# Expert numbers of five groups loaded at once on PE, second-bias products between the next group's first products, table in sections

**Trace summary.** How to read it: one execution, slowest core, us unless ns; L and a number is a source line. 1 busy time by engine, 2 the same in 40 slices (tenths; PEclk the granted TensorE clock), 3 DMA queues, 4 the chain that set the end, 5 groups by cost and what they waited for, 6 DMA issues and landing times.

```text
span 1166.9 us, 26687 instructions
## 1 busy us (share of the span) xinstructions
PE 801.7 (69%) x6926; PEld 634.7 (54%) x6927; DVE 821.5 (70%) x2811; ACT 564.8 (48%) x1004; POOL 532.2 (46%) x504
## 2 busy tenths in 40 slices
PE   3276776466999999924656665667573198888886
PEld 2265665363666666613555664556462066666664
DVE  6898888844888888834678777778655076666674
ACT  3356554203666666606766665665641044444442
POOL 0017666761777776741002231331133545656655
PEclk9778777657999999966887777876965599999998
DMA  9723342145443343325211330420011953333331
GB/s 290 241 83 124 135 147 83 51 143 133 96 90 82 89 91 85 69 91 199 108 73 49 135 111 37 146 74 5 34 39 39 307 122 92 88 92 85 92 85 35
DMA packets 157961, 121.69 MB, mean 104 GB/s; under 512 B 105344, under 2 KB 121614, under 8 KB 157896
## 3 DMA queue, kind: packets, MB, share of 16 engines
q1 hardware_dynamic: 139528, 83.26, 25.7%
q0 software_dynamic: 17216, 35.46, 9.0%
q10 hardware_dynamic: 1152, 2.23, 0.5%
HBM read 61.23 MB, written 47.04 MB: 93 GB/s over the span
## 4 chain that ended last, share of the span: by engine, by line
PE 42%; issue 15%; DVE 12%; ACT 7%; POOL 6%; DMA 3%; SPq 1%; ACTq 1%; DVEq 0%; POOLq 0%
PE ps L919 6%; PE ps L938 5%; PE ps L921 5%; PE ps L920 5%; PE ps L939 5%; PE ps L940 5%; POOL slots L536 4%; PE ps L1000 3%; PE ps L930 3%; PE ps L989 2%; DVE stage L1413 2%; PE ps L825 2%; ACT stage L736 1%; ACT eb L692 1%; DVE stage L1389 1%
## 5 line engine op out<-in xcount | busy, mean ns | idle before, releaser
L692 ACT ACTIVATE eb<-ps,cw 128x256 f32<-128x256 f32 (+1 forms) x392 | 205.8, 557 | 210.6 <-PE ps L921 192.5
L1342 DVE TENSOR_TENSOR adjF<-eb,adjI 128x512 f16<-128x512 f32 x274 | 191.7, 700 | 36.9 <-ACT adjI L696 28.8
L938 PE MATMUL ps<-wx,adjI 128*128 x1096 | 199.3, 220 | 0.7 <-DVE adjF L1342 0.6
L940 PE MATMUL ps<-wx,adjF 128*128 x1096 | 198.3, 219 | 0.0
L939 PE MATMUL ps<-wx,adjI 128*128 x1096 | 198.2, 219 | 0.0
L1341 DVE CAST adjI<-eb 128x512 f16<-128x512 f32 x235 | 109.1, 464 | 106.1 <-ACT eb L692 103.0
L919 PE MATMUL ps<-rows,wx 128*128 128x256 f16 (+1 forms) x392 | 126.5, 323 | 67.1 <-DMA rows<-slots 33.7
L989 PE MATMUL ps<-cw,stage 128*128 128x128 f32 x256 | 56.6, 360 | 120.4 <-DVE stage L1413 120.0
L938 PEld LDWEIGHTS ps<-wx,adjI 128*128 128x128 f16 x1096 | 107.2, 98 | 36.4 <-issue 22.1
L920 PE MATMUL ps<-rows,wx 128*128 128x256 f16 (+1 forms) x392 | 125.9, 321 | 0.0
L921 PE MATMUL ps<-rows,wx 128*128 128x256 f16 (+1 forms) x392 | 125.7, 321 | 0.0
(11 more groups left out here) (199 smaller groups left out, 1831.1 us busy)
## 6 DMA issues: line engine op xcount, KB each, us to landing
adjI<-in_adj_dram SPq DMA_DIRECT2D x32, 1024.0 KB, 5.4
eb<-ys SPq DMA_DIRECT2D x32, 256.0 KB, 5.0
adjI<-slots SPq DMA_DIRECT2D x59, 130.0 KB
slots<-padr POOLq DMA_DIRECT2D x16, 272.0 KB, 5.6
stage<-in_L_ffn_W_dram SPq DMA_DIRECT2D x3, 1024.0 KB, 9.1
slots<-padr SPq DMA_DIRECT2D x9, 288.0 KB, 2.5
slots<-padr ACTq DMA_DIRECT2D x8, 272.0 KB
rows<-slots SPq DMA_TRANSPOSE x98
```

The lines of the kernel that those rows point to most:

```text
L692: last = nc.scalar.activation(place(l, hbuf(q), c), place(l, bank(q), c), ACT.Gelu, bias=bias, scale=1.0 / WS)
L938: nc.tensor.matmul(o, hhi[k][:, at:at + P], weight(l, e, own, 1, 0), start=False, stop=False)
L940: last = nc.tensor.matmul(o, hlo[k][:, at:at + P], weight(l, e, own, 1, 0), start=False, stop=(c == 3 and h == g // P - 1))
L1342: nc.vector.tensor_tensor(lo, hbuf(q), hi, ALU.subtract).then_inc(S["lo"], 1)
```

**Starting point.**

| | before |
|---|---|
| median of 3 runs | 1170.28 us |
| the profiled execution's own time | 1168.62 us |
| its span | 1166.9 us |
| PE busy | 801.7 us (69%) |
| VectorE (DVE) busy | 821.5 us (70%) |
| ScalarE (ACT) busy | 564.8 us (48%) |
| GpSimd (POOL) busy | 532.2 us (46%) |
| PE busy from 400 to 490 us (first expert layer) | 88.75 of 90 us |
| PE busy from 990 to 1060 us (second expert layer) | 58.48 of 70 us |

**Computes.**

```python
# first expert layer: 8 experts, 2 per token, hidden width 512
h = gelu(einsum('end,edh->enh', xe, W1) + b1[:, None, :])
y = einsum('enh,ehd->end', h, W2) + b2[:, None, :]
out = (weights[:, :, None] * sel).sum(axis=1)
# second expert layer: 8 experts, 2 per token, hidden width 256
h = gelu(einsum('td,edh->teh', xf, W1) + b1[None])
y = einsum('teh,ehd->ted', h, W2) + b2[None]
out = einsum('ted,te->td', y, mf)
```

**Modification.** Four things change in the expert stages:

- PE loads the expert numbers of several groups with one call into one set of registers: of six groups before the first, of five groups at the head of each turn of the loop (5 registers for l = 0, 10 for l = 1), of two in the tail. No other body loads any.
- The second-bias products of group n stand behind the first of the three products of each chunk of the next group's first bank. For l = 1 the two of them are therefore apart.
- For l = 1, ScalarE writes the high half of the first chunk itself by a second gelu, as it did for l = 0, and VectorE casts only the second chunk of that bank.
- The table lies in sections (starts, then expert numbers as pairs, then padding addresses), copied by three instructions in place of one.

```diff
@@ chosen @@
-            eng.load(own, tab[l][0:1, bass.ds(n * 4 + 1, 1 + l)])
+            eng.load(own, tab[l][0:1, bass.ds(n * 2 + QN, 1 + l)])
@@ ScalarE, hidden @@
                         for c, e, own in chunks(l, m, es):
                             bias = bx[l][:, bass.ds(e * NC[l] + own, 1)]
+                            first = bias if c == 0 else first
...
-                        if l == 0 and m == 0:
+                        if m == 0:
                             wait_alone(act, (S["y"], n - 1))
-                            nc.scalar.activation(hhi[k4 % 2][:, 0:N], bank(q), ACT.Gelu, bias=bias, scale=1.0 / WS).then_inc(S["hi"], 1)
+                            nc.scalar.activation(hhi[k4 % 2][:, 0:GS[l]], bank(q)[:, 0:GS[l]], ACT.Gelu, bias=first, scale=1.0 / WS
+                                                 ).then_inc(S["hi"], 1)
@@ PE, experts @@
-                def up(n, k4, m, es):
+                def up(n, k4, m, es, between=None):
...
                         nc.tensor.matmul(o, wh, xg[k4][:, 0:g], start=True, stop=False)
+                        if between:
+                            between(s)
                         nc.tensor.matmul(o, wh, xg[k4][:, g:2 * g], start=False, stop=False)
...
+                def second_bias(n, k4, es):
+
+                    def one(s):
+                        if s == 0:
+                            wait(pe, S["yr"], n - 1)
+                        b2 = b2w[l][:, bass.ds(es[s] * D, D)].rearrange("p (o d) -> p o d", o=1).to_broadcast([33, g // P, D])
+                        nc.tensor.matmul(v3(bank(4 + k4 % 2)[:, 0:g], D), ones33[:, :], b2, start=(s == 0), stop=False)
+
+                    return one
...
-                        wait(pe, S["yr"], n - 1)
-                        for s, e in enumerate(es):
-                            b2 = b2w[l][:, bass.ds(e * D, D)].rearrange("p (o d) -> p o d", o=1).to_broadcast([33, g // P, D])
-                            nc.tensor.matmul(v3(bank(4 + k)[:, 0:g], D), ones33[:, :], b2, start=(s == 0), stop=False)
...
+                def look_up(n, count):
+
+                    wide = 1 + l
+                    eng_ap = tab[l][0:1, bass.ds(n * 2 + QN, 2 * count)].rearrange("p (q k) -> p q k", k=2)[:, :, 0:wide]
+                    pe.load(regs[0:wide * count], eng_ap)
+                    own = [pe.snap(r, min_val=0, max_val=E - 1 - l) for r in regs[0:wide * count]]
+                    known["from"], known["es"] = n, [[own[wide * q + s] + s for s in range(wide)] for q in range(count)]
...
-                def body(n, k4):
-                    now = of(n, k4, not isinstance(n, int) and k4 == 1)
-                    then = of(n + 1, (k4 + 1) % 4, True)
+                def body(n, k4, d):
+                    now, then = of(d), of(d + 1)
+                    bias = second_bias(n, k4, now)
                     for m in range(BANKS[l]):
-                        up(n + 1, (k4 + 1) % 4, m, then)
+                        up(n + 1, (k4 + 1) % 4, m, then, bias if m == 0 else None)
                         down(n, k4, m, now)
...
+                with pe.Fori(1, 1 + turns) as i:
+                    look_up(4 * i + 1, 5)
+                    for d in range(4):
+                        body(4 * i + 1 + d, (1 + d) % 4, d)
@@ VectorE, table @@
-                nc.vector.tensor_copy(tab[l][:, :].rearrange("p (q k) -> p k q", k=4), b[0:1, 0:4 * QN].rearrange("p (k q) -> p k q", k=4)
-                                      ).then_inc(R[l]["tab"], 1)
+                nc.vector.tensor_copy(tab[l][:, 0:QN], b[0:1, 0:QN])
+                nc.vector.tensor_copy(tab[l][:, QN:3 * QN].rearrange("p (q k) -> p k q", k=2),
+                                      b[0:1, QN:3 * QN].rearrange("p (k q) -> p k q", k=2))
+                nc.vector.tensor_copy(tab[l][:, 3 * QN:4 * QN], b[0:1, 3 * QN:4 * QN]).then_inc(R[l]["tab"], 1)
@@ VectorE, hidden @@
-                    if l == 0 and m == 0:
+                    if m == 0:
                         dve.wait_ge(S["hi"], n + 1)
+                        if l == 1:
+                            ch(nc.vector.tensor_copy(hi[:, GS[1]:N], hbuf(q)[:, GS[1]:N]))
                     else:
                         dve.wait_ge(S["gelu"], BANKS[l] * n + m + 1)
-                        if m == 0:
-                            wait(dve, S["y"], n - 1)
                         ch(nc.vector.tensor_copy(hi, hbuf(q)))
```

More of the change, by code:

```diff
@@ L325, in pad_dma @@
             if e < NE[l]:
-                at = eng.value_load(tab[l][0:1, 4 * e + 3:4 * e + 4], min_val=0, max_val=NE[l] * CAP)
+                at = eng.value_load(tab[l][0:1, 3 * QN + e:3 * QN + e + 1], min_val=0, max_val=NE[l] * CAP)
             return eng.dma_start(slots[l][bass.ds(at, GS[l]), :].rearrange("(p h) r -> p (h r)", p=P),
@@ L433, in fetch @@
                 wait_alone(sp, (S["up"], BANKS[l] * (n - 3)))
-                at = sp.value_load(tab[l][0:1, bass.ds(n * 4, 1)], min_val=0, max_val=NE[l] * CAP)
+                at = sp.value_load(tab[l][0:1, bass.ds(n, 1)], min_val=0, max_val=NE[l] * CAP)
                 sp.dma_start_transpose(xg[k][:, 0:2 * GS[l]].rearrange("p (c s) -> p c s", c=2),
@@ L913, in up @@
                     wait(pe, S["gelu"], BANKS[l] * n + m - 3)
-                    if l == 0 and m == 0:
-                        wait(pe, S["hi"], n)
-                    for c, e, own in chunks(l, m, es):
+                    if m == 0:
+                        wait(pe, S["hi"], n - l)
+                    for s, (c, e, own) in enumerate(chunks(l, m, es)):
                         wh, wl = weight(l, e, own, 0, 0), weight(l, e, own, 0, 1)
@@ L922, in up @@
                     last.then_inc(S["up"], 1)
+                def second_bias(n, k4, es):
[5 more added lines that the diff above has]
+                    return one
                 def down(n, k4, m, es):
                     k = k4 % 2
+                    pe.wait_ge(S["lo"], BANKS[l] * n + m + 1)
                     if m == 0:
-                        wait(pe, S["yr"], n - 1)
-                        for s, e in enumerate(es):
-                            b2 = b2w[l][:, bass.ds(e * D, D)].rearrange("p (o d) -> p o d", o=1).to_broadcast([33, g // P, D])
-                            nc.tensor.matmul(v3(bank(4 + k)[:, 0:g], D), ones33[:, :], b2, start=(s == 0), stop=False)
-                    pe.wait_ge(S["lo"], BANKS[l] * n + m + 1)
-                    if l == 0 and m == 0:
                         pe.wait_ge(S["hi"], n + 1)
@@ L948, in experts @@
                 pe.wait_ge(s_q, 2)
-                regs = [[pe.alloc_register(f"expert{l}_{k}{s}") for s in range(1 + l)] for k in range(2)]
+                regs = [pe.alloc_register(f"expert{l}_{k}") for k in range(6 * (1 + l))]
                 known = {}
[L952 to L957, removed]
+                def look_up(n, count):
[4 more added lines that the diff above has]
+                    known["from"], known["es"] = n, [[own[wide * q + s] + s for s in range(wide)] for q in range(count)]
@@ L958, in experts, with of @@
+                def of(d):
+                    return known["es"][d]
+                look_up(0, 6)
                 for m in range(BANKS[l]):
-                    up(0, 0, m, es)
-                def body(n, k4):
-                    now = of(n, k4, not isinstance(n, int) and k4 == 1)
-                    then = of(n + 1, (k4 + 1) % 4, True)
+                    up(0, 0, m, of(0))
+                def body(n, k4, d):
+                    now, then = of(d), of(d + 1)
+                    bias = second_bias(n, k4, now)
@@ L964, in body @@
                     for m in range(BANKS[l]):
-                        up(n + 1, (k4 + 1) % 4, m, then)
+                        up(n + 1, (k4 + 1) % 4, m, then, bias if m == 0 else None)
                         down(n, k4, m, now)
-                groups(pe, l, body)
-                es = of(NQS[l] - 1, (NQS[l] - 1) % 4, True)
+                for n in range(5):
+                    body(n, n % 4, n)
+                turns = (NQS[l] - 7) // 4
+                with pe.Fori(1, 1 + turns) as i:
+                    look_up(4 * i + 1, 5)
+                    for d in range(4):
+                        body(4 * i + 1 + d, (1 + d) % 4, d)
@@ L970, in experts @@
+                n = NQS[l] - 1
+                look_up(n - 1, 2)
+                body(n - 1, (n - 1) % 4, 0)
+                bias = second_bias(n, n % 4, of(1))
+                for s in range(1 + l):
+                    bias(s)
                 for m in range(BANKS[l]):
-                    down(NQS[l] - 1, (NQS[l] - 1) % 4, m, es)
+                    down(n, n % 4, m, of(1))
             experts(0)
```

**Forecast.** PE was taken to set the pace in both expert layers. First-layer loads, cancelling second-layer loads and added pauses summed to +5 to +18 us, taken as +12 us: 1182 us, range 1160 to 1192 us.

**After the run.** New time over old: 1.0634, so slower.

The changed kernel takes 1245.33 us (median of 4 runs, 1237.74 to 1251.19) against 1168.93 us for the kernel before: ratio 1.0634, 95% interval 1.059 to 1.0678. It is slower by 76 us where 13 us was forecast, and the time lies far outside the range of 1160 to 1192 us.

A forecast was written before the change was run, and what follows sets the result against it.

The forecast's parts named there:

- +5 to +6 us in the first expert layer: Head of each first-layer turn: two loads (0.6 us) become one of 1.25 us, 8 turns x 0.65 us, longer first load.
- loads that cancel in the second: Second expert layer, each turn: three stalls go, about 1.5 us, while the head's loads grow by 1.4 us.
- pauses around the 33-row products: Second layer, PE's weight loads: separated bias products have two pairs of pauses, not one, +0.2 us x 59 groups, +10 to +12 us.
- PE sets the pace: Both expert layers: PE busy 88.75 of 90 us in the first; in the second ScalarE and VectorE wait for it.
- the second gelu and the shorter cast lie off its path: Expert layers, ScalarE and VectorE: the extra gelu and shorter cast lie off the path PE sets; no time assigned.
- the head grows by about 1.4 us: Second layer, head of each turn: two loads (1.07 us) become one of ten registers, 2.45 us.
- 1.5 us a turn of smaller stalls go: Second layer: three stalls ahead of groups (0.40, 0.33, 0.22 us) go, about 1.5 us with what their modelled ends hide.
- The price of a register: PE's register loads: 0.24 us for each register, 1.25 us for five, 2.4 to 2.5 us for ten.
- The table's copies: Copying the sectioned table by three instructions: under 1 us.
- the slow side: Whole kernel: the sum's upper end, +18 us; slower by over 1% was given chance 0.46.

**Why the prediction was wrong.**

The forecast was 1182 us: +5 to +6 us in the first expert layer, loads that cancel in the second, and +10 to +12 us of pauses around the 33-row products there. The kernel took 1245.3 us. Two causes made nearly all of the 76 us, and neither was in the sum: first a ring of waits in the second expert layer (37 to 39 us go when it is opened), then a longer stall at the head of each turn, which nothing made up for and which the clock made dearer (36 us go with the grouped load, 5 us of them in the first layer, as forecast).

**The ring of waits, the main cause.** The prediction said that PE sets the pace and that the second gelu and the shorter cast lie off its path. In the kernel before, the bias product had waited for a result only once, for 0.4 us, though with just 0.65 to 0.95 us to spare between heads. The step that failed was to move the product without its wait: the bias product of a group waits for an older group's result, and VectorE takes that result only after the hidden rows of the bank that now stood partly behind the previous bias product. The change made of this a closed ring of 4.38 us a group. Two opposite edits show it. With the products put back behind the bank the kernel took 1206.5 us; with the products left where the change put them and VectorE merely taking the result ahead of the hidden rows it took 1208.5 us, at 3.28 us a group. Moved in the kernel before, with only the table in sections beside them, the products cost 26.5 us, at 3.97 us a group. The gelu that had been called off the path is one of the ring's steps: with the products moved and the single-group loads kept, the kernel took 1209.0 us with the gelu and 1195.2 us without it.

**The long stall and the clock, the second cause.** The prediction said that ten registers take 2.4 to 2.5 us, and the median was 2.49 us; that the head grows by about 1.4 us, and its stall grew from 1.49 to 3.00 us; and that 1.5 us a turn of smaller stalls go, which cancels it. The smaller stalls went, but the step "these cancel" failed, for two reasons.

The first is the ring. With the single-group loads put back into the changed kernel a group still took 4.37 us outside the head: the small stalls lie inside the wait for the result, so in the changed kernel their going saved nothing, and the head's growth was paid in full. Turns at a granted clock of 0.99 or 1.00 show it without the clock: 15.3 to 15.6 us in the kernel before, 17.95 us in the changed kernel with the single-group loads put back, 19.4 us in the changed kernel. The mean turn of the changed kernel was 20.25 us. Of the 4.8 us that a turn grew, about 2.5 us are then the ring (with its gelu and the split pauses), 1.45 us the longer stall, and 0.85 us the clock.

The second is the clock, and it weighs most where the ring is open. Behind the stall of 3 us the granted clock fell to 0.50, 1.2 GHz, for 3 us while PE was busy; three of twelve turns of the changed kernel kept 0.99 or 1.00 all the same. In the kernel before, eleven of twelve turns ran at 1.00. With the bias products put back behind the bank but the ten registers loaded at once, no turn ran at 1.00, the mean was 0.88 and a turn 17.96 us. At full clock I estimate that turn as four groups of 3.1 to 3.2 us and the stall of 3.2 us, about 15.8 us; the remaining 2.2 us I put down to the clock, an estimate and not a measurement. Measured is that, with the load in two calls, turns of one and the same execution took 16.41 us at a clock of 1.00 and 17.36 us at 0.90. The Trainium skill, "TensorE: Matmul & The Clock Gate", section "HAM oscillation — how this bites in real kernels", tells of a loop whose waits between bursts of matmuls send the clock down, so that each burst starts at the lower level. The trace agrees in kind, with 0.50 behind a stall of 3.00 us, but not for every burst, as the three turns at 0.99 or 1.00 show.

**What held.** The price of a register: 0.306 us for one, 0.537 for two, 1.31 for five, 2.49 for ten. The Trainium skill, "Runtime: NRT & Kernel Launch", section "Instruction fetch mechanics", gives about 200 ns a register for such loads from HBM even in bulk; by it ten would take 2.0 us as an estimate. Here the table lies in SBUF and the slope is (2.49 - 0.31) / 9 = 0.24 us, and that decides. The first expert layer: 228.7 to 233.8 us, +5.1 us, as forecast, and 228.9 us with the single-group loads put back; there the clock stayed at 1.00 from 290 to 490 us in both kernels. The pauses, nearly: 3.28 us a group with two bias products apart against 3.1 to 3.2 us with them together, 0.1 to 0.2 us where 0.2 was forecast (the two kernels differ in the order of VectorE's steps too); but in the changed kernel they vanish inside the 4.38 us. The table's copies: 0.60 us in one, 0.68 us in three.

**Where the range went wrong.** The estimate of the slow side ended at +18 us because it priced each moved piece by its own length. Neither a ring of waits nor the clock is a length of any instruction. The ring could have been asked of the kernel before: VectorE's result stands directly behind the hidden rows in the program, and it came only 0.76 us ahead of the bias product at 1040.92 us. Of the clock that kernel gave a hint and no more: one of its twelve turns ran at 0.89 behind a stall of 1.62 us, and there were no longer stalls in its loop to tell what they would do.

The two causes bear on each other, as the small stalls show, so what each edit takes away is not its share of a fixed sum. What single kernels leave open: why the time at the lower clock grew as it did (a mean of 0.83 without the second gelu, 0.91 with it), and what the changed kernel takes with both the bias products and the loads put back, which no run has.

**What to carry to other kernels.**

When an instruction that waits is moved ahead of others, the others wait too: follow what they start, on every engine, and see whether it comes back to the semaphore that was moved. A wait that the profile hardly shows may have little to spare: read how long before it its signal came. The order of two steps on the engine that signals (here the result ahead of the hidden rows) can open such a ring at no cost. A batch of sequencer work of the same total is not neutral: short stalls may lie inside another wait, where taking them away saves nothing, while one long stall is paid in full, and the matmuls after it may run at half the clock. So read the granted clock right behind each stall, over many turns.

**What the hardware showed that was not expected.**

One load instruction that fills ten registers takes 2.49 us, against 0.306 us for one: 0.25 us a register, so a bulk load saves little. The level of the clock behind a stall differed from turn to turn of one execution. With stalls of 3 us in the changed kernel it fell in nine turns of twelve and stayed at 0.99 or 1.00 in three. With stalls of 2.21 us (the load in two calls, the bias products put back) three turns of eleven took 16.4 us, one of them shown at 1.00, and the others 17.2 to 17.5 us, one shown at 0.90. With stalls of about 1.5 us it stayed at 1.00 in eleven turns of twelve in the kernel before, but in eight of twelve in the changed kernel with single-group loads. And a change that shortened each group by 0.41 us, the gelu taken back, left the second expert layer as long as it was (328.2 against 327.7 us), with eleven of twelve turns at 20.46 to 20.51 us and the mean granted clock down from 0.91 to 0.83.
